# Pairwise field interaction: the wait for a free store slot at TensorE in place of VectorE, and another transfer split by rows

### Which function is being tuned?

```python
BATCH, NUM_FIELDS, DIM = 4096, 32, 64
_PAIRS = np.array(list(combinations(range(NUM_FIELDS), 2)))   # 496 pairs
xi = x[:, _PAIRS[:, 0], :]                  # x: (4096, 32, 64) float32
xj = x[:, _PAIRS[:, 1], :]
out = jnp.einsum('bpd,ped->bpe', xi, W) * xj   # W: (496, 64, 64) float32
```

### What does the change do?

At the first step of each ring slot the wait for the store no longer stands in VectorE's program but in TensorE's, ahead of the matmul into bank 3, the last of the step. All loads of x are now issued whole. The last of the four weight loads is issued in two parts, rows 0 to 67 and 68 to 127, on the queue of SyncE.

```diff
-        def x_load_rows(t, g):
-            if (t, g) != (TILES // 2, 0):
-                return [slice(0, P)]
-            return [slice(0, 68), slice(68, P)]
+        def w_load_rows(c):
+            return [slice(0, 68), slice(68, P)] if c == W_LOADS - 1 else [slice(0, P)]
...
-                sp.dma_start(w_t[:, at], w_dram[c]).then_inc(w_loaded[c], 16)
+                for r in w_load_rows(c):
+                    sp.dma_start(w_t[r, at], w_dram[c, r]).then_inc(w_loaded[c], 16)
...
-                for r in x_load_rows(t, g):
-                    act.dma_start(x_t[r, g * LOAD_SLABS:(g + 1) * LOAD_SLABS, :].rearrange("p m b -> p (m b)"),
-                                  x_dram[t, g, r]).then_inc(x_loaded[g], 16)
+                act.dma_start(x_t[:, g * LOAD_SLABS:(g + 1) * LOAD_SLABS, :].rearrange("p m b -> p (m b)"),
+                              x_dram[t, g]).then_inc(x_loaded[g], 16)
...
-            def ring(block):
-                s, q = divmod(block, STORE_BLOCKS)
-                if q == 0 and s >= STORE_SLOTS:
-                    dve.wait_ge(stored[s % STORE_SLOTS], 16 * (s // STORE_SLOTS))
-                return (s % STORE_SLOTS * STORE_BLOCKS + q) * COLS
...
-                    at = ring(block)
+                    at = block % (STORE_SLOTS * STORE_BLOCKS) * COLS
...
                     for (bank, h, sender, _), window in zip(matmuls(step), W_WINDOWS[o]):
                         at = window * DIM
+                        if bank == 3:
+                            s, q = divmod(t * BLOCKS + first_block[o], STORE_BLOCKS)
+                            if q == 0 and s >= STORE_SLOTS:
+                                pe.wait_ge(stored[s % STORE_SLOTS], 16 * (s // STORE_SLOTS))
```

More of the change, by code:

```diff
@@ L148, in half @@
             return slice(h * DIM, (h + 1) * DIM)
-        def x_load_rows(t, g):
-            if (t, g) != (TILES // 2, 0):
-                return [slice(0, P)]
-            return [slice(0, 68), slice(68, P)]
-        def x_count(t, g):
-            return 16 * sum(len(x_load_rows(u, g)) for u in range(t + 1))
+        def w_load_rows(c):
+            return [slice(0, 68), slice(68, P)] if c == W_LOADS - 1 else [slice(0, P)]
         @block.sync
@@ L200, in _ @@
                     while x_seen <= max(slabs_read(step)) // LOAD_SLABS:
-                        dve.wait_ge(x_loaded[x_seen], x_count(t, x_seen))
+                        dve.wait_ge(x_loaded[x_seen], 16 * (t + 1))
                         x_seen += 1
                     dve.wait_ge(step_ready, t * N_STEPS + o + 1)
-                    at = ring(block)
+                    at = block % (STORE_SLOTS * STORE_BLOCKS) * COLS
                     if step[0] == "four":
@@ L235, in _ @@
                     while x_seen <= max(sender for _, _, sender, _ in matmuls(step)) // 2 // LOAD_SLABS:
-                        pe.wait_ge(x_loaded[x_seen], x_count(t, x_seen))
+                        pe.wait_ge(x_loaded[x_seen], 16 * (t + 1))
                         x_seen += 1
                     while t == 0 and w_seen <= w_load_end[o]:
-                        pe.wait_ge(w_loaded[w_seen], 16)
+                        pe.wait_ge(w_loaded[w_seen], 16 * len(w_load_rows(w_seen)))
                         w_seen += 1
```

### What does the profiler show before the change?

The page is one execution under the profiler, slowest core; times in us unless marked ns, Lnnn a source line. Parts: engine busy times, 40 slices in busy tenths (PEclk is TensorE's granted clock), DMA queues, the critical chain, the costliest instruction groups (busy, mean ns, idle before and its releaser), DMA issues.

```text
span 1319.8 us, 9063 instructions
## 1 busy us (share of the span) xinstructions
PE 1038.5 (79%) x4096; PEld 363.1 (28%) x4096; DVE 1143.8 (87%) x544; POOL 0.2 (0%) x4
## 2 busy tenths in 40 slices
PE   5998878887787787887688878788787887888880
PEld 1333322222222232222222223222232222222230
DVE  4999989998898898989789989889898998899990
POOL 0000000000000000000000000000000000000000
PEclk9999999999999999999899999999999998999995
DMA  9999999999999999999999999999999999999997
GB/s 404 429 428 423 433 427 432 436 426 427 432 431 433 422 432 429 435 433 421 427 433 432 430 427 428 429 433 433 428 423 435 430 435 421 432 433 431 433 433 314
DMA packets 20777, 562.36 MB, mean 426 GB/s; under 512 B 2307, under 2 KB 2307, under 8 KB 2307
## 3 DMA queue, kind: packets, MB, share of 16 engines
q1 hardware_dynamic: 18432, 528.23, 93.4%
q10 hardware_dynamic: 2307, 33.56, 6.0%
HBM read 41.68 MB, written 520.09 MB: 426 GB/s over the span
## 4 chain that ended last, share of the span: by engine, by line
DMA 65%; DVE 30%; PE 3%; issue 0%; DVEq 0%
DMA out_laid<-store_ring 64%; DVE store_ring L207 26%; PE products L243 3%; DVE store_ring L219 2%; DVE store_ring L213 2%; DMA x_t<-in_x 1%; DVEq L130 0%; DVEq L192 0%
## 5 line engine op out<-in xcount | busy, mean ns | idle before, releaser
L243 PE MATMUL products<-x_t,w_t 64*128 64x512 f32 x4096 | 1038.5, 628 | 248.6 <-DVE store_ring L207 205.2
L207 DVE TENSOR_TENSOR store_ring<-products,x_t 128x2048 f32<-128x2048 f32 x448 | 995.5, 2282 | 121.1 <-DMA out_laid<-store_ring 104.3
L243 PEld LDWEIGHTS products<-x_t,w_t 64*128 64x128 f32 x4096 | 363.1, 190 | 923.2 <-DVE store_ring L207 569.8
L213 DVE TENSOR_TENSOR store_ring<-products,x_t 128x2048 f32<-128x2048 f32 x32 | 73.2, 2289 | 21.0 <-PE products L243 19.7
L219 DVE TENSOR_TENSOR store_ring<-products,x_t 64x1024 f32<-64x1024 f32 x64 | 78.1, 1220 | 3.5 <-DMA out_laid<-store_ring 2.6
L267 POOL MEMSET const-uint8-127<- 128x1 uint8 x1 | 0.1, 103 | 0.0
L267 POOL MEMSET const-bfloat16-1.0<- 128x1 bf16 x1 | 0.1, 102 | 0.0
L267 POOL MEMSET const-float32-0.0<- 128x1 f32 x1 | 0.1, 99 | 0.2 <-issue 0.2
L267 POOL MEMSET const-float32-1.0<- 128x1 f32 x1 | 0.1, 99 | 0.0
## 6 DMA issues: line engine op xcount, KB each, us to landing
out_laid<-store_ring SPq DMA_DIRECT2D x124, 4096.0 KB, 30.4
x_t<-in_x ACTq DMA_DIRECT2D x15, 2048.0 KB, 20.0
w_t<-in_w SPq DMA_DIRECT2D x4, 1984.0 KB, 24.9
x_t<-in_x ACTq DMA_DIRECT2D x1, 1088.0 KB
x_t<-in_x ACTq DMA_DIRECT2D x1, 960.0 KB
```

What stands on the lines that cost most here:

```text
L207: last = nc.vector.tensor_tensor(store_ring[:, at:at + 4 * COLS].rearrange("p (q b) -> p q b", q=4), products[:, slot, :].rearrange("p (q ...
L213: last = nc.vector.tensor_tensor(store_ring[:, at:at + 4 * COLS].rearrange("p (n q b) -> p n q b", n=2, q=2), products[:, slot, :].rearran ...
L243: last = nc.tensor.matmul(products[:, slot, bank * COLS:(bank + 1) * COLS], w_t[half(h), at:at + P], x_t[half(h), sender // 2, :], start=T ...
```

### How fast was the old version?

| of the profiled execution | |
|---|---|
| its own time | 1321.59 us |
| span of the core | 1319.8 us |
| TensorE matmuls | 1038.5 us busy (79%) |
| VectorE | 1143.8 us busy (87%) |
| store queue and weights (q1) | 528.23 MB, 93.4% of the 16 DMA engines' span |
| queue of x (q10) | 33.56 MB in 2307 packets, 6.0% |
| mean rate of DMA | 426 GB/s |
| chain that ended last | DMA 65%, VectorE 30%, TensorE 3% |
| VectorE waits for a store | 104.3 us in 82 waits at line 207 |
| store of 4 MB, issue to landing | 30.4 us (median of 124) |

### What was expected?

The prediction took the stores to bound the kernel and summed 1321.0 us as base, 0 for the moved wait, 0 for the split and 0.5 for the start to 1321.5 us, with a range of 1316 to 1326 us.

### What happened to the run time?

The edit hardly moved the run time (+0.15%).

The changed kernel took 1323.54 us in the median of 22 runs (1322.83 to 1324.8), the kernel before 1321.58 us in 22 runs beside it. The ratio is 1.0015, with a 95% interval from 1.0009 to 1.0022: about 2 us slower. The profiled execution of the changed kernel took 1324.03 us, with a span of 1322.2 us (before: 1319.8).

What follows compares the result with a forecast made beforehand.

Steps and rivals of the forecast that it cites:

- The store bound: Stores set the pace, 9.8 and 9.7 us a store; VectorE needs 8.9 us a turn and idles about 0.8 us.
- The moved wait: Slot wait moved from VectorE to TensorE: the 0.8 us idle moves along, stores issue up to 1 us later; worth 0 us.
- The last matmul after the slot's release: TensorE's last matmul of the step now stands ahead of VectorE's four multiplications, estimated at 0.5 to 1.0 us.
- The split: Cut moved from x mid-run to the last weights: bytes for each DMA engine stay, each equally busy; 0 us.
- The start: Before the first store, uneven last weights let some engines end loads early and wait: plus 0 to 2 us, taken as 0.5.
- The two terms of the moved cut together: The split's unchanged bytes for each DMA engine, 0 us, and the engines' wait for the first store, 0.5 us.
- The strongest way to slower: Most DMA engines idle 2 to 3 us before the first store, later refill costs 2 us at tile borders: 1325.5 us; slower 0.21.

### Why was the prediction right in its range, and where a step failed?

The main cause first. The change made the kernel 2 us slower (1321.58 to 1323.54 us) because it moved the uneven cut of one transfer to a place where the cut gains nothing. At x, beside the stores, the cut is worth 2.1 us: with the wait at TensorE the kernel took 1321.36 us with x cut and 1323.5 us with nothing cut. At the last weights it is worth nothing: 1323.54 us. There the load stands at the start of the run, with nothing but loads on the DMA engines until the first store; 15 of them write rows of one half of the partitions at once, and from 27 to 30 us a row of 15.9 KB takes 1.19 us in place of 0.60 us. The rate fell from 429 and 436 GB/s to 337 and 269 GB/s in the two windows from 24 to 32 us. With the cut moved alone the kernel took 1323.78 us; with the wait moved alone, 1321.36 us against 1321.66 us of the kernel before.

The store bound. The prediction said that the stores set the pace and VectorE idles some 0.8 us a slot. Right: the turn of a slot is 9.69 us after and was 9.7 us before, and that idle time is 0.79 us, now for TensorE.

The moved wait, put at 0 us. Right. The last matmul after the slot's release was put at 0.5 to 1.0 us; 1.16 us passed from release to VectorE's start, more than the estimate. It stayed off the path, as argued: the stores' time from issue to landing fell from 30.4 to 28.6 us, and the wait alone gave a ratio of 0.9997 (0.9988 to 1.0006).

The split, "bytes for each DMA engine stay, so each is busy as long as before: 0 us". This step failed. The bytes do stay, but the same bytes don't take the same time everywhere: in the load of x beside stores a row took 0.62 us, in the last weights 0.94 us in the mean and 1.19 us in the worst stretch. A cut of 64 and 64 rows, with equal shares and all else as in the changed kernel, took 1328.13 us against 1323.5 us with no cut: 4.6 us, and 128 rows over 16 engines at 0.59 us more each are 4.7 us. With two column halves in place of row halves it took 1323.55 us, so it isn't the second transfer. With x cut at tile 1 in place of tile 4 it took 1321.81 us, so it isn't the early place in the run as such. That it is the lack of stores beside the load is the reading left; x also has a queue of its own, and that difference wasn't tested.

The start, "some engines end their loads earlier and wait for the first store", plus 0 to 2 us, taken as 0.5. This term was of another kind than forecast. The DMA share stood at 1.03 and 0.99 through the dip: no engine waited. They were busy, at half rate. The two terms of the moved cut together, forecast at 0.5 us, measured 2 us. The rest of the gap between the sum, 1321.5 us, and the 1323.54 us is its base: 1321.0 us from three runs, where 22 runs have 1321.58 us. The range of 1316 to 1326 us held the result by its width and not by its mechanism.

The strongest way to slower named 2 to 3 us of idle time at the start plus 2 us at the tile borders, 1325.5 us. The direction came, the mechanism didn't.

What the prediction didn't see at all is what the cut is worth where it was. With no cut anywhere and the wait at TensorE the kernel took 1323.5 us, and with x cut 1321.36 us. The likely reason is that the cut deals fewer rows to the DMA engine that ends last: with no cut one engine works alone from 1314 us on and ends 6.1 us behind all others. In the changed kernel the deal is the same, 4 rows in place of 8 for most engines, but an estimate from the row times leaves them next to nothing of it: 4 rows at 1.13 to 1.19 us are 4.5 to 4.8 us, and 8 rows at 0.60 us are 4.8 us. The four engines with 21 rows in place of 8 carry their 13 rows more besides. At the end the changed kernel has a DMA share of 0.34 at 1314 to 1316 us and 0.23 at 1316 to 1318 us, the work of about four to five engines, where the kernel before has 0.15 and 0.15. Whether the very last of them is one of the four or the one that ends last without a cut stays open, as the profile's rows don't number the DMA engines; the time is that of the kernel with no cut at all.

### What carries over to other kernels?

A load that covers only one half of the 128 partitions can halve the DMA rate when nearly all DMA engines work on it at once (210 against 433 to 440 GB/s here), and the DMA engines still look fully busy: read GB/s beside the share. If a transfer is to be dealt out unevenly to even up the ends of the DMA engines, its place decides what that is worth: beside the stores it saved about 2 us of 1323 at either of two places, among loads alone it saved nothing. And with the stores as the bound, a start of VectorE that came a microsecond later after each release cost nothing (ratio 0.9997), even though the chain's shares changed from 65% DMA to 37%.

### What did the runs show of the hardware?

- The number of rows decides how many DMA engines a transfer uses: two parts of 68 and 60 rows left 19 small packets, two parts of 64 rows left 32 (18448 on q1 in place of 18432 for one part with 16).
- Full stores and loads together leave the DMA engines unequal: with the same rows of loads and stores for each, one engine ended 6.1 us behind all others in a span of 1321.5 us. Which engines took the 0.52 MB of instructions on q8 the trace doesn't tell, so they may have a part in it. The Trainium skill, page "DMA: Bandwidth & Descriptors", section "Latency and other measured facts", calls two of the 16 engines, 7 and 15, usually slower than the rest, and takes as its best guess the descriptor rings of transfers that GpSimd issues. Here SyncE and ScalarE issue all transfers of the kernel and one engine lags even so; the trace agrees with the page no further, as it can't tell which one.
- Row packets of one half of the partitions take double the time while nearly all DMA engines write there: 1.19 to 1.23 us from 27 to 30 us, with loads alone. With stores beside them they took 0.62 us in the loads of x, and 0.73 us in the mean in the last weights once only four or five engines still loaded.
